# Reordered first loads and four more split products in the opening of a two-layer residual kernel

## What was changed

SyncE's first loads come in another order: after W1 come the row b2, columns 2 and 3 (issued by ScalarE before), b1, W2, and then row tile 0. Only ups 0 to 15 and downs 0 to 3 stay plain; downs 4 to 7 are split products, for which W2 of sample 0 and block 1 of h get high and low parts on ScalarE and GpSimd. ScalarE's table load for the square root stands at the head of its program. The openings of all engines are ordered anew; the constants of the waits follow from the new numbers.

```diff
-    PLAIN_UP, PLAIN_DOWN = 2 * PER, PER
+    PLAIN_UP, PLAIN_DOWN = 16, 4
+    SPLIT_W1, SPLIT_W2, SPLIT_H = PLAIN_UP // PER, PLAIN_DOWN // PER, PLAIN_DOWN // BLOCK
...
 # SyncE, opening
                 load_w1(0)
+                load_first_b2()
+                load_first_cols(sp, 2)
+                load_first_cols(sp, 3)
+                load_b1(0)
+                load_w2(0)
                 load_first_rows(0)
-                load_first_b2()
                 load_first_cols(sp, 4)
-                load_w2(0)
                 load_first_cols(sp, 5)
-                load_b1(0)
                 load_first_cols(sp, 6)
...
 # ScalarE, opening
                 load_first_cols(act, 0)
                 load_first_cols(act, 1)
-                load_first_cols(act, 2)
                 load_ids()
-                load_first_cols(act, 3)
+                load_table()
+                w2_high(0)
                 spread_b2()
                 relu(0)
+                relu(1)
                 standard(0)
-                relu(1)
+                h_high(1)
                 standard(1)
...
 # GpSimd, opening
                 bias_rows(0)
+                w2_low(0)
                 bias_rows(1)
                 bias_rows(2)
                 bias_rows(3)
                 bias_rows(4)
+                h_low(1)
+                w_diagonal(0)
                 bias_rows(5)
-                w_diagonal(0)
                 bias_rows(6)
+                w_low(0, 0)
                 bias_rows(7)
-                w_low(0, 0)
                 w_low(0, 1)
+                w2_low(1)
                 w_low(0, 2)
+                h_low(2)
                 w_low(0, 3)
-                h_low(2)
-                w2_low(1)
                 bias_rows(8)
...
 # TensorE, down(i)
                 else:
                     if i % BLOCK == 0:
-                        pe.wait_ge(hlo_done, blk - 1)
-                    if i % PER == 0:
-                        pe.wait_ge(w2lo_done, m)
+                        pe.wait_ge(hlo_done, blk + 1 - SPLIT_H)
+                    if i % PER == 0 or i == PLAIN_DOWN:
+                        pe.wait_ge(w2lo_done, m + 1 - SPLIT_W2)
...
 # TensorE, opening
                 up(4)
+                up(5)
                 down(0)
                 down(1)
-                up(5)
+                up(6)
+                up(7)
                 down(2)
-                up(6)
                 down(3)
-                up(7)
                 down(4)
                 down(5)
+                up(8)
+                up(9)
                 down(6)
                 down(7)
-                up(8)
-                up(9)
                 up(10)
                 up(11)
+                up(12)
+                up(13)
+                up(14)
                 turn(0)
                 turn(1)
                 turn(2)
+                up(15)
                 turn(3)
-                up(12)
-                up(13)
-                up(14)
-                up(15)
                 down(8)
+                down(9)
                 out_high(0)
-                down(9)
+                out_high(1)
+                turn(4)
+                turn(5)
                 out_low(0)
```

More of the change, by code:

```diff
@@ L204, in load_w1 @@
                 row = l0_row(m, D)
[L205 to L208, removed]
+                if m >= 2 and PER * (m - 2) < PLAIN_UP:
+                    sp.wait_ge(up_done, min(PER * (m - 1), PLAIN_UP))
+                if m - 2 >= SPLIT_W1:
+                    sp.wait_ge(w1lo_done, m - 1 - SPLIT_W1)
                 sp.dma_start(w1[:, m % 2], w1_all[ds(row, D), :].rearrange("(k p) a -> p k a", p=P)
@@ L214, in load_w2 @@
                 if m == 2:
-                    sp.wait_ge(down_done, PER)
-                if m >= 3:
-                    sp.wait_ge(w2lo_done, m - 2)
+                    sp.wait_ge(down_done, PLAIN_DOWN)
+                if m - 2 >= SPLIT_W2:
+                    sp.wait_ge(w2lo_done, m - 1 - SPLIT_W2)
                 sp.dma_start(w2[:, m % 2], w2_all[ds(row, A), :]).then_inc(w2_in[m % 2], 16)
@@ L359, in w1_high @@
                 act.wait_ge(w1_in[m % 2], 16 * (m // 2 + 1))
-                if m >= 4:
+                if m - 2 >= SPLIT_W1:
                     act.wait_ge(up_done, PER * (m - 1))
@@ L380, in relu @@
                     act.wait_ge(b1_in[m], 16)
-                if 2 <= blk < 4:
+                if 0 <= blk - 2 < SPLIT_H:
                     act.wait_ge(down_done, BLOCK * (blk - 1))
-                if blk >= 4:
-                    act.wait_ge(hlo_done, blk - 3)
+                if blk - 2 >= SPLIT_H:
+                    act.wait_ge(hlo_done, blk - 1 - SPLIT_H)
                 nc.scalar.activation(hT[:, blk % 2, :], h_ps[blk % 2][:], ACT.Relu, bias=b1[:, m:m + 1]
@@ L426, in opening @@
                 load_first_cols(act, 1)
-                load_first_cols(act, 2)
                 load_ids()
-                load_first_cols(act, 3)
+                load_table()
+                w2_high(0)
                 spread_b2()
                 relu(0)
+                relu(1)
                 standard(0)
-                relu(1)
+                h_high(1)
                 standard(1)
+                w_high(0, 0)
                 standard(2)
-                w_high(0, 0)
+                standard(3)
+                normalise(0)
                 w_high(0, 1)
-                standard(3)
+                standard(4)
+                normalise(1)
+                w2_high(1)
                 w_high(0, 2)
-                standard(4)
-                normalise(0)
-                normalise(1)
+                w_high(0, 3)
+                standard(5)
                 normalise(2)
+                standard(6)
                 normalise(3)
-                w_high(0, 3)
                 relu(2)
-                standard(5)
                 h_high(2)
-                w2_high(1)
+                normalise(4)
+                standard(7)
                 x1_high(0)
                 x1_high(1)
-                standard(6)
                 x1_high(2)
-                w1_high(2)
[L455 to L459, removed]
+                x1_high(3)
+                relu(3)
+                normalise(5)
+                normalise(6)
+                normalise(7)
+                w1_high(2)
                 x_hi(16)
+                x1_high(4)
                 finish(0)
-                normalise(6)
+                finish(1)
+                x1_high(5)
                 standard(8)
[L464 to L468, removed]
                 x_hi(17)
+                x1_high(6)
                 standard(9)
+                w_high(1, 0)
                 h_high(3)
-                w_high(1, 0)
                 finish(2)
-                x1_high(6)
                 x1_high(7)
+                normalise(8)
                 standard(10)
-                normalise(8)
                 normalise(9)
@@ L577, in opening @@
                 add_rows(0)
+                statistics(0)
                 add_rows(1)
-                statistics(0)
+                statistics(1)
+                mean_variance(0)
+                mean_variance(1)
+                rstd_start(0)
                 add_rows(2)
-                mean_variance(0)
-                rstd_start(0)
-                statistics(1)
+                add_rows(3)
+                statistics(2)
                 rstd_newton(0)
-                statistics(2)
-                add_rows(3)
@@ L587, in opening @@
-                mean_variance(1)
                 statistics(3)
-                rstd_start(1)
-                rstd_newton(1)
+                rstd_end(0)
                 mean_variance(2)
                 add_rows(4)
+                rstd_start(1)
+                mean_shift(0)
+                statistics(4)
+                mean_variance(3)
                 rstd_start(2)
+                rstd_newton(1)
                 rstd_newton(2)
-                rstd_end(0)
+                mean_variance(4)
@@ L596, in opening @@
                 add_rows(5)
[L597 to L600, removed]
                 rstd_end(1)
+                rstd_start(3)
+                mean_shift(1)
+                rstd_newton(3)
+                add_rows(6)
+                statistics(5)
+                rstd_start(4)
                 rstd_end(2)
[L603 to L606, removed]
+                mean_variance(5)
@@ L607, in opening @@
                 mean_shift(2)
                 rstd_end(3)
+                statistics(6)
                 mean_shift(3)
-                add_rows(6)
+                mean_variance(6)
                 add_rows(7)
-                statistics(5)
-                statistics(6)
+                rstd_start(5)
+                rstd_newton(4)
+                rstd_newton(5)
                 statistics(7)
-                mean_variance(5)
-                mean_variance(6)
+                rstd_start(6)
@@ L617, in opening @@
+                rstd_end(4)
+                mean_shift(4)
```

(69 more changed lines are left out.)

## The program it belongs to

```python
w1, w2 = W1[ids0], W2[ids0]                     # 512x128 and 128x512 per sample
h = relu(einsum('bsh,bha->bsa', x, w1) + b1[ids0])
y = x + einsum('bsa,bah->bsh', h, w2) + b2[ids0]
x = x + layernorm(y) * gamma[ids0] + beta[ids0]
x = x + einsum('bsd,bdh->bsh', x, W[ids1]) + b[ids1]   # W: 512x512 per sample
```

## Baseline

| | before |
|---|---|
| median of 3 runs | 313.4 us (312.79 to 314.53) |
| the profiled execution | 313.07 us |
| its span | 311.3 us |
| TensorE (PE) busy | 302.7 us, 97% of the span |
| VectorE, ScalarE, GpSimd busy | 225.8, 213.1, 225.7 us |
| mean granted TensorE clock | 0.995 |
| chain that ended last | PE 95%, DMA 2%, DVE 1%, SPq 1% |

### One profiled run, no edit

How to read it: one execution, slowest core, us unless ns; L and a number is a source line. 1 busy time by engine, 2 the same in 40 slices (tenths; PEclk the granted TensorE clock), 3 DMA queues, 4 the chain that set the end, 5 groups by cost and what they waited for, 6 DMA issues and landing times.

```text
span 311.3 us, 4771 instructions
## 1 busy us (share of the span) xinstructions
PE 302.7 (97%) x1406; PEld 243.1 (78%) x1406; DVE 225.8 (73%) x643; ACT 213.1 (68%) x383; POOL 225.7 (73%) x185
## 2 busy tenths in 40 slices
PE   5889999999999999999999999999999999999995
PEld 5334688888888888888888888888888888888884
DVE  0069968795987869597786969778695977889610
ACT  1138787985795868788497858958686874857431
POOL 0197968799689995999959996899959995541000
PEclk9799999999999999999999999999999999999999
DMA  7999695888866787758876897667967381111122
GB/s 211 381 372 317 209 337 168 224 248 249 269 145 207 237 319 203 213 164 272 255 192 192 238 288 238 152 194 244 293 215 202 110 297 35 69 67 69 69 101 101
DMA packets 40817, 65.13 MB, mean 209 GB/s; under 512 B 6101, under 2 KB 10197, under 8 KB 40790
## 3 DMA queue, kind: packets, MB, share of 16 engines
q1 hardware_dynamic: 40210, 63.77, 65.5%
q10 hardware_dynamic: 580, 1.05, 1.2%
HBM read 48.03 MB, written 16.78 MB: 208 GB/s over the span
## 4 chain that ended last, share of the span: by engine, by line
PE 95%; DMA 2%; DVE 1%; SPq 1%; ACT 0%; issue 0%
PE out_ps L814 55%; PE h_ps L814 16%; PE down_ps L814 15%; PE turn_ps L876 9%; DMA w<-w_all 2%; SPq L186 1%; DVE turn_ps L564 0%; DVE x1T_lo L571 0%; PE out_ps L876 0%; PE turn_ps L814 0%; ACT hT L385 0%; ACT out_sb L421 0%; DVE y L520 0%; DVE rstd L549 0%; SPq L209 0%
## 5 line engine op out<-in xcount | busy, mean ns | idle before, releaser
L814 PE MATMUL out_ps<-x1T_hi,w_hi 128*128 128x512 f32 x256 | 100.0, 391 | 0.0
L814 PE MATMUL out_ps<-x1T_hi,w_lo 128*128 128x512 f32 x256 | 99.7, 389 | 0.0
L723 POOL TENSOR_TENSOR xrow<-xrow,b_rows 128x512 f32<-128x512 f32 x64 | 82.2, 1292 | 12.7 <-ACT b_rows L356 12.7
L814 PE MATMUL out_ps<-x1T_lo,w_hi 128*128 128x512 f32 x256 | 68.6, 390 | 0.0
L412 ACT ACTIVATE x1T_hi<-turn_ps,gamma_beta 128x512 fp32r<-128x512 f32 x62 | 41.9, 690 | 37.7 <-DVE turn_ps L564 37.7
L564 DVE SCALAR_TENSOR_TENSOR turn_ps<-turn_ps,gamma_beta,xT 128x512 f32<-128x512 f32 x62 | 44.0, 752 | 32.4 <-PE turn_ps L876 31.9
L403 ACT ACTIVATE y<-y,shift,rstd 128x512 f32<-128x512 f32 x64 | 52.0, 817 | 21.9 <-DVE shift L555 21.6
L728 POOL TENSOR_TENSOR xT_lo<-xT,xT_hi 128x512 fp32r<-128x512 f32 x48 | 62.2, 1296 | 1.5 <-ACT xT_hi L352 1.5
L520 DVE TENSOR_TENSOR y<-down_ps,xrow 128x512 f32<-128x512 f32 x64 | 43.7, 684 | 22.4 <-PE down_ps L814 22.0
L814 PEld LDWEIGHTS out_ps<-x1T_hi,w_hi 128*128 128x128 f32 x256 | 48.1, 188 | 10.2 <-ACT x1T_hi L412 0.2
L814 PEld LDWEIGHTS out_ps<-x1T_hi,w_lo 128*128 128x128 f32 x256 | 48.1, 188 | 9.9
(11 more groups left out here) (51 smaller groups left out, 362.9 us busy)
## 6 DMA issues: line engine op xcount, KB each, us to landing
out_cols<-out_sb SPq DMA_DIRECT2D x64, 256.0 KB, 2.7
xrow<-x_rows SPq DMA_DIRECT2D x30, 512.0 KB, 6.7
xT<-x_cols SPq DMA_DIRECT2D x28, 512.0 KB, 5.9
w<-w_all SPq DMA_DIRECT2D x8, 1024.0 KB, 7.5
w<-w_all SPq DMA_DIRECT2D x16, 256.0 KB, 5.3
b_rows<-b_all SPq DMA_DIRECT2D x7, 256.0 KB, 8.1
xT<-x_cols ACTq DMA_DIRECT2D x4, 256.0 KB, 4.0
xrow<-x_rows SPq DMA_DIRECT2D x4, 256.0 KB, 6.0
```

What stands on the lines that cost most here:

```text
L723: nc.gpsimd.tensor_tensor(xrow[:, i % XR, :], xrow[:, i % XR, :], b2_rows[:, m % 2, :], ALU.add).then_inc(rowbias_done, 1)
L814: mm = nc.tensor.matmul(out, lhsT, rhs, start=first and n == 0, stop=last and n == len(terms) - 1)
```

## Measured

About level: a run takes 0.49% less time than it did.

The changed kernel took 311.74 us (median of 14 runs, 311.3 to 312.13), the kernel before beside it 313.03 us (14 runs, 311.4 to 314.53). The ratio is 0.9951, with a 95% interval of 0.9937 to 0.9966: 0.3 to 0.6% faster. The profiled execution took 311.84 us, its span is 310.1 us.

What follows compares the result with a forecast made beforehand. The prediction took TensorE to bound the kernel, its early progress being what counts. It summed 1.3 + 0.6 + 0.2 + 0.7 - 0.5 = 2.3 us off 313.4, so 311.1 us, range 309.3 to 313.0.

Steps and rivals of the forecast that it cites:

- TensorE bounds the kernel, and the pace after the opening is the same: Behind 27 us TensorE has no gap the change could fill; only how early it gets there counts, later pace unchanged.
- W1 lands 1.3 us earlier: At the start, W1's load releases the first matmul; with two columns moved behind it, it takes 1.3 us less.
- The clock drop is 0.4 likely to go, worth 1.7 us: Ups 0 and 1 at clock 0.50: a shorter idle gap may avoid it, up to 1.7 us, chance 0.4, counted 0.7.
- Four split products save 0.6 us; with the wait ahead of them 0.2 more: Downs 4 to 7, split, save 0.6 us; less waiting around them, net of the new h_low(1) wait, 0.2 us.
- GpSimd's two extra pieces cost 0.4 us: Two more pieces on GpSimd, 2.5 us, ahead of h_low(2) and the last w_low, give back 0.4 us near down 8.
- The earlier need of columns may cost a bit, 0.1 us: Column loads for ups 12 to 15, needed 2 to 4 us earlier, may cost 0.1 us.

## Afterwards

### Why the prediction was right in direction and near in size, and wrong inside

**The main cause.** The change is 1.3 us (0.5%) faster because W1 lands earlier, which starts TensorE 2 to 3 us sooner and spares it a drop of its clock; it is not faster by more mainly because TensorE's new order asks for columns of x before they have landed, ahead of products that need no new column, and these columns land 1.0 to 1.8 us later than before. With the new order of loads alone the kernel took 309.84 us (0.9901 of before), 1.9 us less than the whole change. When TensorE's new order of ups and downs was put into that kernel, and nothing else, it took 312.35 us (0.9977): the order alone costs 2.4 us of a gain of 3.1 (by the ratios).

**"TensorE bounds the kernel, and the pace after the opening is the same": held.** Down 11, a product behind the opening, started at 50.41 us before and at 49.24 after, 1.17 us apart, and the spans differ by 1.2 us.

**"W1 lands 1.3 us earlier": right mechanism, too small.** The first product began at 5.92 us and not 8.98, 3.06 us earlier in this pair of profiles (at least 1.9 against the other profiles with the old loads, which had 8.28 and 7.87). W1 had shared the DMA engines with four columns and a row tile; with two of the columns and the row tile behind it, it landed in 3.0 us and not 6.1. Which of the two moves did it was not tried. The Trainium skill says in "DMA: Bandwidth & Descriptors" (section "Issuing engines are not separate DMA queues") that loads of different issuing engines run on the same 16 DMA engines and interleave. The traces agree as far as they go: W1 on SyncE's queue landed sooner when ScalarE's queue carried two columns less.

**"The clock drop is 0.4 likely to go, worth 1.7 us": it went.** The granted clock was 0.50 from 9 to 12 us before and 1.00 after, and ups 0 and 1 took 1.95 us and not 3.58. With 17 warm-up products in place of 10 and nothing else, the kernel before took 310.57 us (0.9952), so the drop behind the idle stretch cost it about 2 us (2.1 by the medians; 1.5 by the ratio, with 0.7 to 2.3 in its interval). The spread of the kernel before fits this: of its 52 runs beside the experiments three took 309.8 to 310.6 us, at a mean granted clock of 1.0, and all others 312.0 or more, all but one of them at 0.999 or less. The Trainium skill, in "TensorE: Matmul & The Clock Gate" (section "Part 1: The HAM clock gate"), calls the gate binary, at 1.2 or 2.4 GHz, and the number of slow matmuls "run-variable". This case's rows agree with the two levels (0.50 and 1.00, with values between only where a window holds a change), and the runs of before spread over 3.1 us (311.4 to 314.53) where those of the changed kernel, whose idle stretch at that place is 0.90 us, spread over 0.8.

**"Four split products save 0.6 us; with the wait ahead of them 0.2 more": of about that size, but not clear of noise.** A split product takes 0.7 us in the rows of the changed kernel, a plain one 0.86. The new wait for the low part of h is 1.1 us, the losses that it replaced were 1.5 us. With downs 4 to 7 plain the changed kernel took 312.06 us against 311.74, 0.3 us more (0.7 by the ratios, 0.9974 and 0.9951, whose intervals overlap). The whole change on the old loads took 312.36 us (0.9983 of before, 0.9962 to 1.0004).

**"GpSimd's two extra pieces cost 0.4 us": not seen as such.** Down 8 did not wait for the low part of h; the one new wait behind it, 0.43 us ahead of the second layer's first product, was for VectorE. Starting the changed kernel later by 0.76 us cost nothing, so GpSimd's chain, which starts from the product behind ups 0 and 1, did not set the end.

**"The earlier need of columns may cost a bit, 0.1 us": this is the step that failed.** It looked at ups 12 to 15 alone. Up i needs column i of x, and the columns that came too late were 4, 7 and 8, with waits of 1.56, 0.81 and 0.73 us. Two facts were there beforehand, and were not put together: the loads ran at 370 GB/s between 9 and 12 us, with the DMA engines fully busy, so that a TensorE 4.7 us ahead must meet them; and ups 5 to 9 had been moved ahead of downs that need no column. Besides, the loads themselves came later, because more of them stand ahead on SyncE: column 4 was asked for at 6.28 us and not 4.35 and landed 1.8 us later, columns 7 and 8 landed about 1 us later, and by 16 us 4.27 MB had been moved and not 4.78. The wait for column 4 comes from the early start and the later landing, and not from the order, as up 4 has the same place in both orders: TensorE was ready for it at 10.28 us, and in the kernel before it had landed at about 10.2. The waits for columns 7 and 8 come with the new order as well.

The total came near (2.3 us forecast, off the 313.4 us of three runs; 1.3 measured, off the 313.03 us of fourteen) by luck, because two errors of opposite sign met: in the profiled pair the gains at the start were 4.7 us and not 2.0, and what was given back was about 4 us and not 0.5. With 0.49% the outcome also fell just into the class "within 0.5%", which had been given 0.32, and not into "faster by over 0.5%", which had 0.62.

**What stays open.** Whether the later landing comes from SyncE's issues alone, each of which takes it some 0.4 us, was not tried, nor whether columns 2 and 3 issued by ScalarE behind W1 would have kept both gains. Nor was the split with the old order of TensorE. Of the 2.4 us that the order costs the rows account for about 2.1; in that pair of profiles 0.35 us more come from the moment at which column 4 landed.

### What to carry to other kernels

Price a reordering by two times, when the engine is ready and when the data lands: once an opening waits for its loads, an earlier start is worth only as much as the work that needs no new load, and that work belongs between the arrivals, not behind them. Change the order of loads and the order of products one at a time, since here one gave 1.0% and the other took 0.8% of it back. Where TensorE idles for some microseconds ahead of its first real work and its clock falls, a few more idle products are worth a try: here seven of them gave as much as the whole change.

### What the runs showed of the hardware

The granted clock column says 1.00 for the first 6 us in both kernels, but the warm-up products tell otherwise. Ten (20 matmuls) took 4.57 us in the kernel before, and seventeen of them 6.12 us. In the trace with seventeen each of these matmuls shows 421 ns up to 4.8 us and 275 ns from 5.8 us on, with 1.00 in the column all the while. In the kernel with the new loads alone the first 512-column matmul, at 5.80 us, took 1190 ns and later ones 592, again at 1.00. So the array ran at half speed at first, and the column does not show it.

The fall of the clock came after 3.3 us of idle time in the kernel before, and TensorE stayed at 0.50 through its first two products; in the changed kernel with the old loads it came at 9.3 us, after 2.6 us of idle time and 1.0 us of work, and lasted to 12.7 us.

Moving two loads of 0.26 MB each from ScalarE's queue to SyncE's left the traffic of SyncE's queue by 16 us unchanged (3.73 and 3.74 MB), so that the total sank by 0.5 MB. An issue of such a load takes SyncE about 0.43 us, and in the first microseconds its issues stand end to end.
